# Two attention layers of a decoder as one stream of 64 units each, with the softmax scaling on GpSimd and the query products between the units

## The chip, the cores and the metric

One NeuronCore of a Trainium2 chip runs the whole program. The metric is the device time of one execution in microseconds, 2763.39 us as the median of two runs before the change (2761.65 and 2765.13 us). The engines are TensorE (PE: matrix products and transposes into the eight banks of PSUM), VectorE (DVE), ScalarE (ACT), GpSimd (POOL, which reads and writes SBUF alone) and SyncE (SP, which starts the transfers here). Each runs its own instructions strictly in order, and they wait for each other by semaphores only.

## The reference

A decoder of four layers, each with self-attention, cross-attention and a feed-forward part, twelve sublayers over x of 4 batches x 256 tokens x 256 channels in f32. Two sublayers are rewritten by the change:

```
L1 attention:  q, k, v = x @ Wq, x @ Wk, x @ Wv      16 query heads, 4 key/value heads, 128 wide
               q, k -> q*cos + rotate_half(q)*cos    (the cosine alone, so q' = (q + rotate_half(q))*cos)
               softmax(q k^T / sqrt(128)) v, 256 x 256 scores per head and batch, no mask; then @ Wo
L2 cross:      q = x @ Wq + bq;  k, v = ctx @ Wk + bk, ctx @ Wv + bv    (16 and 4 heads, 128 wide)
               q = rmsnorm(q)*wq, k = rmsnorm(k)*wk   (mean of squares over the 128 of a head)
               softmax(q k^T / sqrt(128) + mask) v, then @ Wo
L0 FFN:        layer norm over the 1024 values gelu(...) of a token, then 8-bit rounding, second product
```

After each sublayer x becomes layernorm(x + result).

## The kernel before

The sublayers run one after another, each in one or more blocks that start with all engines together. Activations lie transposed in SBUF (x_T: channels on partitions, 1024 tokens along). A **unit** is one query head with one batch: 256 x 256 scores. Both L1 and L2 cross have 64 units, and before the change each runs four loops over the key/value heads, each a group of four query heads, 16 units.

The class Attention holds a unit's steps, lines 220 to 345. PE computes scores (L226, two products of 256 columns into one of two banks). DVE takes the row maximum (L232; in L2 one custom instruction adds the mask as well, L243), ACT the exponential with its row sums (L256), DVE the reciprocal of the sums (L264) and the scaled probabilities (L273, `normalise`). PE transposes them (L285, `turn`), ACT copies them out of PSUM (L294), PE multiplies with the values (L304, `values_T`) and DVE copies the result (L340). Units are staggered. In step s PE issues scores(s), values(s-4), turn(s-2), while DVE issues max(s), the scaling of s-1 and the copy of unit s-5. The score, turn and value banks are pairs: scores(u) waits for the exponential of u-2, values(u) for the copy of u-2.

Each group of L1 begins with its projections (L1787 for the q and k of five heads, L1794 for v), two banks in turn, DVE copying each bank with the cosine (L1834, L1837) or plainly (L1840). The weights were turned by two POOL instructions (L1769, L1770). Only then its 16 units run, and the next group starts when the last of them has drained.

L2 cross does the same with more steps. Products (L1992) are copied by ACT with the bias (L2060) and squared (L2062), PE averages the squares by a product with a 128 x 32 matrix (L2000), ACT takes the root (L2051), DVE the reciprocal of 128 x 512 (L2091), PE spreads one row over the partitions (L1981), DVE multiplies q and k by it (L2099). v has its bias as a product of one row (L2012, L2014). A block `l2_cross_counts` of its own runs ahead.

The order of all of this is written out by hand, engine by engine: whoever stands behind a waiting instruction on its engine waits too.

## Time and profile before

| what | value |
| --- | --- |
| median of the runs | 2763.39 us |
| the profiled execution | 2764.71 us, its span 2762.8 us |
| PE, DVE, ACT, POOL busy | 2139.8, 1254.7, 866.4, 310.4 us |
| L1 attention, from 678 us to its output product | 254.4 us |
| L2 cross, from 1602.5 us to its output product | 361.6 us |
| mean granted clock of PE | 0.871 |

A row of the timeline has the start in us from the span's start, the time of the record, engine, line and operation, the tiles written and read, the sizes and how many instructions were merged; in brackets how long the engine had been idle before and who ended it. Records of PE overlap by some 0.1 to 0.2 us, so the distance of two starts is the better length. An f32 product of 512 columns stands as two instructions. The granted clock is 1.00 at 2.4 GHz and 0.50 at 1.2 GHz.

### The profile page before, as it was taken

To read this page: it belongs to the slowest core of one execution; us is meant where nothing else is said; L and a number is where in the kernel's file an instruction comes from. 1 tells how busy PE (TensorE), PEld (TensorE's weight loads), DVE (VectorE), ACT (ScalarE), POOL (GpSimd) and SP (SyncE) were. 2 spreads that over 40 slices of the span, in tenths; PEclk is the share of its full clock that TensorE was granted. 3 is DMA by queue.
4 is the path that set the end of the run, shared out by engine and by line. 5 is a ranking of instruction groups with operands and counts; after the bars stand their busy time and mean duration, and the time that the engine had idled before them with its cause. 6 is when DMAs were issued, how large, how long until landed. Compare 5 with 4: busy or idle time off the path is not lost. (4 is left out here: it accounts for less than half of the span.)

```text
span 2762.8 us, 32044 instructions
## 1 busy us (share of the span) xinstructions
PE 2139.8 (77%) x10593; PEld 1308.6 (47%) x10596; DVE 1254.7 (45%) x3451; ACT 866.4 (31%) x1901; POOL 310.4 (11%) x431
## 2 busy tenths in 40 slices
PE   2888885034998978888438689999979998889987
PEld 0333443012666845445314435654756665544444
DVE  2000896985555435554543634554322123326532
ACT  0000563224334314443342135554212222314421
POOL 0000343211000011110101000000011112010000
PEclk9999666555999988998769889998989999899998
DMA  4221001010000010000101010000001110100000
GB/s 116 52 55 35 1 1 40 0 44 20 12 11 11 0 48 16 16 16 8 21 10 46 1 47 1 11 11 0 0 24 35 34 34 1 10 18 1 1 1 16
DMA packets 99438, 57.14 MB, mean 21 GB/s; under 512 B 64826, under 2 KB 94345, under 8 KB 99018
## 3 DMA queue, kind: packets, MB, share of 16 engines
q1 hardware_dynamic: 83954, 51.71, 6.7%
q10 hardware_dynamic: 15384, 4.13, 0.8%
q8 instruction: 59, 0.97, 0.1%
q14 instruction: 41, 0.34, 0.0%
HBM read 51.95 MB, written 2.82 MB: 20 GB/s over the span
## 5 line engine op out<-in xcount | busy, mean ns | idle before, releaser
L226 PE MATMUL banks<-work 128*128 128x256 f32 (+1 forms) x784 | 234.4, 432 | 69.5 <-POOL work L2671 37.8
L304 PE MATMUL banks<-probs_T,work 128*128 128x256 f32 (+1 forms) x768 | 200.0, 386 | 12.0 <-DVE work L340 11.7
L226 PEld LDWEIGHTS banks<-work 128*128 128x128 f32 (+1 forms) x784 | 154.4, 217 | 105.5 <-issue 55.8
L3246 PE MATMUL banks<-weights_even,x_T 128*128 128x384 f32 x512 | 177.7, 492 | 10.0 <-PEq L3162 10.0
L256 ACT ACTIVATE probs<-masked_scores,neg_max 128x256 f32<-128x256 f32 (+1 forms) x264 | 131.4, 498 | 143.4 <-DVE neg_max L243 142.9
L427 POOL TENSOR_SCALAR norm_rstd<-norm_moments 128x1 f32<-128x1 f32 x96 | 24.2, 252 | 1333.3 <-DVE norm_moments L416 1333.0
L436 ACT ACTIVATE x_T<-banks 128x256 f32<-128x256 f32 x96 | 36.8, 383 | 383.1 <-PE banks L393 381.8
L451 PE MATMUL banks<-weights_odd,work 128*128 128x256 f32 (+1 forms) x656 | 146.8, 383 | 3.9 <-PEq L3619 1.1
L304 PEld LDWEIGHTS banks<-probs_T,work 128*128 128x128 f32 (+1 forms) x768 | 118.9, 171 | 64.4 <-issue 36.1
L727 PE MATMUL banks<-work 9*128 9x512 bf16 x1024 | 137.1, 628 | 0.0
L451 PEld LDWEIGHTS banks<-weights_odd,work 128*128 128x128 f32 (+1 forms) x656 | 124.5, 192 | 22.4 <-issue 5.2
L3316 DVE TENSOR_TENSOR work<-work,banks 128x384 f32<-128x384 f32 x64 | 35.4, 554 | 215.2 <-POOL work L3298 200.3
L285 PE MATMUL banks<-ident,probs 128*128 128x128 f32 x780 | 127.2, 288 | 4.0 <-DVE probs L273 3.2
L727 PE MATMUL banks<-work,weights_odd 9*128 9x512 bf16 x512 | 82.3, 627 | 58.1 <-DMA work<-value_weight_pieces 46.2
L273 DVE TENSOR_SCALAR probs<-probs,inv_sum 128x256 f32<-128x256 f32 x392 | 123.7, 358 | 7.0
L294 ACT ACTIVATE probs_T<-banks 128x512 f32<-128x512 f32 (+1 forms) x196 | 114.0, 582 | 39.1 <-PE banks L285 39.1
L3246 PEld LDWEIGHTS banks<-weights_even,x_T 128*128 128x128 f32 x512 | 94.1, 193 | 63.5 <-issue 12.5
L409 DVE TENSOR_TENSOR x_tok<-banks,x_tok 128x256 f32<-128x256 f32 x64 | 27.1, 423 | 205.9 <-PE banks L451 201.2
L285 PEld LDWEIGHTS banks<-ident,probs 128*128 128x128 f32 x780 | 96.6, 147 | 49.5 <-issue 19.1
L393 PE MATMUL banks<-ident,x_tok 128*128 128x128 f32 x192 | 50.4, 355 | 71.3 <-DVE x_tok L420 67.4
L706 DVE TENSOR_SCALAR work<-banks,weights_even 128x512 f32<-128x512 f32 x4 | 2.7, 742 | 220.0 <-PE banks L727 220.0
L340 DVE COPY work<-banks 128x256 f32 (+1 forms) x192 | 80.5, 419 | 42.6 <-PE banks L304 41.8
(437 smaller groups left out, 4033.9 us busy)
## 6 DMA issues: line engine op xcount, KB each, us to landing
work<-input_pieces SPq DMA_DIRECT2D x144, 48.0 KB
weights_even<-in_L_ffn_w_gate SPq DMA_DIRECT2D x16, 192.0 KB, 2.6
weights_even<-in_L_ffn_w_up SPq DMA_DIRECT2D x16, 192.0 KB, 3.7
weights_even<-in_L_ffn_w_down SPq DMA_DIRECT2D x8, 384.0 KB, 4.5
weights_even<-in_L_ffn_w SPq DMA_DIRECT2D x2, 1024.0 KB
weights_odd<-in_L_attn_Wo SPq DMA_DIRECT2D x1, 2048.0 KB
weights_odd<-in_L_attn_Wq SPq DMA_DIRECT2D x8, 256.0 KB
weights_even<-in_L_xattn_W_o SPq DMA_DIRECT2D x8, 256.0 KB, 2.7
```

The source lines that it names most:

```text
L226: mm = pe.matmul(out[:, qt, 0:n], q[:, qt * P:(qt + 1) * P], k[:, 0:n], start=(i == 0), stop=(i == len(parts) - 1))
L256: last = act.activation(self.probs[:, u % self.PROBS, qt, 0:n], src, ACT.Exp, bias=self.neg_max[:, u % 2, qt:qt + 1], scale=-1.0 if masked ...
L273: last = dve.tensor_scalar(p, p, self.inv_sum[:, u % 8, qt:qt + 1], None, ALU.mult)
L285: mm = pe.transpose(self.turn_bank[u % 2][:, at:at + P], self.probs[:, u % self.PROBS, qt, kt * P:(kt + 1) * P], self.ident[:, :])
L294: act.activation(self.probs_T[:, u % 3, 0:n], self.turn_bank[u % 2][:, 0:n], ACT.Copy).then_inc(self.turn_copied, 1)
L304: mm = pe.matmul(self.value_bank[u % 2][rows, 0:S], w, self.probs_T[:, u % 3, kt * S:(kt + 1) * S], start=(kt == 0), stop=(kt == QT - 1))
L340: dve.tensor_copy(out, self.value_bank[u % 2][rows, 0:S]).then_inc(self.values_copied, 1)
L393: mm = pe.transpose(self.turn_bank[t % 2][:, c * P:(c + 1) * P], self.core.x_tok[:, t, c * P:(c + 1) * P], self.core.ident[:, :])
L436: act.activation(self.core.x_T[:, :, t * P:(t + 1) * P], self.turn_bank[t % 2][:, 0:D].rearrange("p (c t) -> p c t", c=DC), ACT.Copy).then ...
L451: mm = pe.matmul(out, a[:, t * P:(t + 1) * P], w, start=(i == 0 and bias is None), stop=(i == len(rhs_tiles) - 1))
L727: mm = pe.matmul(bank[2 * n + kv][:, :], weights[rows, :], spread_x[rows, i % 2, m, :], start=False, stop=(e == self.IN_TURN - 1))
L3246: mm = pe.matmul(bank[2 * n + s % 2][:, 0:self.W], core.x_T[:, c, t * P:(t + 1) * P], self.w_in[k][:, c, n, :], start=(c == 0), stop=(c == ...
```

## The change

- L1 and L2 cross each run one stream of 64 units. All keys and values (4 heads) are projected ahead. The queries of head 0 (L2: of 0 and 1) come ahead too, the others between the units: in L1 one 512-token half of the next head at the end of every even step, in L2 at the end of the steps 4h-8 and 4h-6.
- `normalise` is split: DVE keeps the reciprocal (`invert_sums`), POOL does the two multiplications (`attn.scale(pool, ...)`).
- L2 no longer multiplies the queries by their norm. The means of squares (q_mean) are copied, transposed to a column per token (turn_means), get the epsilon on DVE and the power -1/2 on POOL; DVE then applies that number to the scores with the mask in one instruction per 128 queries (mask_scores), and takes the row maximum in another. The keys are normalised as before, with both norm weights. The bias of v is added by DVE.
- Weights load in other pieces, and the next sublayer's loads stand behind this one's (L1: behind the second turning of weights, L2: behind the queries of head 7).
- L0 FFN: the Gelu also writes its sums and the mean comes from them; the statistics stay. The two exponent shifts are both -6.375, and L0's first queries take the channel halves in the other order: same instructions.

```diff
     def normalise(self, dve, base, u, causal=False):
         self.invert_sums(dve, base, u)
+        self.scale(dve, base, u, causal)
+
+    def scale(self, dve, base, u, causal=False):
         dve.wait_ge(self.inv_ready, base + u + 1)
...
-    SHIFTS = (-6.5, -6.375)
+    SHIFTS = (-6.375, -6.375)
...
-                    act.activation(hidden[:, t, :], hidden[:, t, :], ACT.Gelu).then_inc(a.sem, 1)
+                    act.activation(hidden[:, t, :], hidden[:, t, :], ACT.Gelu,
+                                   accum_out=self.h_sum[:, t:t + 1]).then_inc(a.sem, 1)
...
 class L1Attention:
             def _(pool):
...
+                for u in range(self.UNITS):
+                    i, rest = divmod(u + 2, self.R * B)
+                    if rest == 0 and 1 <= i < self.HKV - 1:
+                        turn_queries(i + 1)
+                    attn.scale(pool, base, u)
...
             def _(pe):
...
+                for s in range(self.UNITS + attn.VALUES_LAG):
+                    h, b = divmod(s, B)
+                    if s < self.UNITS:
+                        if b == 0:
+                            pe.wait_ge(q_copied, 2 * (h + 1))
+                        attn.scores(pe, base, s, [(q_T[:, h % self.Q_RING, b * S:(b + 1) * S],
+                                                   k_T[:, h // self.R, b * S:(b + 1) * S])])
+                    u = s - attn.VALUES_LAG
+                    if 0 <= u < self.UNITS:
+                        attn.values_T(pe, base, u,
+                                      lambda kt: v[:, u // B // self.R, u % B * QT + kt, :])
+                    if 0 <= s - attn.TURN_LAG < self.UNITS:
+                        attn.turn(pe, base, s - attn.TURN_LAG)
+                    if b % 2 == 0 and h + 1 < self.H:
+                        q_item(pe, h + 1, b // 2)
...
             def _(dve):
...
+                for s in range(self.UNITS + attn.OUT_LAG):
+                    h, b = divmod(s, B)
+                    if s < self.UNITS:
+                        attn.row_max(dve, base, s)
+                    if 0 <= s - 1 < self.UNITS:
+                        attn.invert_sums(dve, base, s - 1)
+                    if b % 2 == 0 and h + 1 < self.H:
+                        rotate_queries(h + 1, b // 2)
+                    u = s - attn.OUT_LAG
+                    if 0 <= u < self.UNITS:
+                        b = u % B
+                        attn.copy_values_T(dve, base, u, attended_T[u // B][:, b * S:(b + 1) * S])
...
 class L2Cross:
+        def heads_at(s, first, step=4):
+            h, rest = divmod(s - first, step)
+            return [h] if rest == 0 and 0 <= h < self.H else []
...
             def _(pe):
...
+                def queries(s):
+                    for h in heads_at(s, -4):
+                        q_mean(h, 1)
+                    for h in heads_at(s, -8):
+                        q_item(h, 0)
+                    for h in heads_at(s, -6):
+                        q_mean(h, 0)
+                        q_item(h, 1)
+                    for h in heads_at(s, -3):
+                        turn_means(h)
...
             def _(act):
...
+                def queries(s):
+                    for h in heads_at(s, -5):
+                        act.wait_ge(q_averaged, 2 * h + 2)
+                        if h >= 1:
+                            act.wait_ge(means_turned, h)
+                        act.activation(means[0:64, :], bank[1][0:64, :], ACT.Copy).then_inc(means_copied, 1)
+                    for half in range(2):
+                        for h in heads_at(s, 2 * half - 9):
+                            square_query(h, half)
...
             def _(dve):
...
+                def queries(s):
+                    for half in range(2):
+                        for h in heads_at(s, 2 * half - 9):
+                            dve.wait_ge(q_squared, 2 * h + half + 1)
+                            dve.tensor_scalar(q_T[:, h % self.Q_RING, spans[half]], bank[0][:, :],
+                                              self.bq[:, h:h + 1], None, ALU.add).then_inc(q_copied, 1)
+                    for h in heads_at(s, -4):
+                        dve.wait_ge(means_turned, h + 1)
+                        dve.tensor_scalar(self.spread_q[:, h % self.Q_RING, :, :],
+                                          bank[1][:, 0:S].rearrange("p (t a e) -> p a t e", t=4, a=2)[:, :, :, 0],
+                                          1e-6, None, ALU.add).then_inc(eps_added, 1)
...
+                for s in range(UNITS + attn.OUT_LAG):
+                    if s < UNITS:
+                        mask_scores(s)
+                    if 0 <= s - 1 < UNITS:
+                        attn.invert_sums(dve, base, s - 1)
+                    if s < UNITS:
+                        row_max(s)
+...
+                        attn.copy_values_T(dve, base, u, attended_T[u // B][:, b * S:(b + 1) * S])
+                    queries(s)
```

`_(pe)`, `_(act)`, `_(dve)` and `_(pool)` are the programs of the four engines; ScalarE's loop calls exp(s), copy_turned(s-2) and queries(s). The first place is VectorE in the units of L1, before the change: maximum, reciprocal, two scalings, value copy.

```order
L232 TENSOR_REDUCE neg_max<-banks 128x2 [waits scores_ready]
L264 RECIPROCAL inv_sum<-row_sum 128x2 [waits probs_ready]
L273 TENSOR_SCALAR probs<-probs,inv_sum 128x256 [waits inverse_sum_ready]
L273 TENSOR_SCALAR probs<-probs,inv_sum 128x256
L340 ISA [waits attended_ready]
L340 COPY work<-banks 128x256
```

The same place now, two steps of it, an even and an odd one (L1874 is rotate_queries):

```order
L232 TENSOR_REDUCE neg_max<-banks 128x2 [waits scores_ready]
L264 RECIPROCAL inv_sum<-row_sum 128x2 [waits probs_ready]
L1874 SCALAR_TENSOR_TENSOR work<-banks,weights_odd 128x512 [waits l1_queries_ready]
L344 COPY work<-banks 128x256 [waits attended_ready]
L232 TENSOR_REDUCE neg_max<-banks 128x2 [waits scores_ready]
L264 RECIPROCAL inv_sum<-row_sum 128x2 [waits probs_ready]
```

The scalings are gone, and in the even step the value copy stands behind the copy of the query half.

The second place is VectorE in the units of L2 now, from the end of a step 4h-9 on (L344 the value copy, L2195 the query copy, L2213 mask_scores, L2220 the maximum, L2199 the epsilon):

```order
L344 COPY work<-banks 128x256 [waits attended_ready]
L2195 TENSOR_SCALAR work<-banks,weights_odd 128x512 [waits l2_cross_queries_squared]
L2213 SCALAR_TENSOR_TENSOR masked_scores<-banks,weights_odd 128x256 [waits probs_ready,l2_cross_query_inverses_ready,scores_ready]
L2213 SCALAR_TENSOR_TENSOR masked_scores<-banks,weights_odd 128x256
L264 RECIPROCAL inv_sum<-row_sum 128x2 [waits probs_ready]
L2220 TENSOR_REDUCE neg_max<-masked_scores 128x2 [waits l2_cross_scores_masked]
L344 COPY work<-banks 128x256 [waits attended_ready]
L2199 TENSOR_SCALAR weights_odd<-banks 128x8 [waits l2_cross_means_turned]
```

And TensorE in the step 4h-8 that goes with it (L2081 is q_mean, L2072 q_item):

```order
L226 MATMUL banks<-work 128x256 [waits probs_ready,l2_cross_queries_copied]
L226 MATMUL banks<-work 128x256
L308 MATMUL banks<-probs_T,work 128x256 [waits attended_copied,turned_probs_copied]
L308 MATMUL banks<-probs_T,work 128x256
L289 MATMUL banks<-ident,probs 128x128 [waits turned_probs_copied,probs_normalised]
L289 MATMUL banks<-ident,probs 128x128 x3
L2081 MATMUL banks<-work,weights_odd 32x512 [waits l2_cross_queries_squared]
L2072 MATMUL banks<-x_T,weights_odd 128x512 [waits l2_cross_queries_copied,l2_cross_queries_squared]
```

The query product that the copy L2195 needs is the last thing of this step, and the scores of this same step are masked on VectorE behind that copy.

## Rows read from the trace of the kernel before

**Rows 1.** Busy time by stretch; columns as in the first row.

```profile
core 0: us, PE busy (x) PEld busy (x) DVE busy (x) ACT busy (x) POOL busy (x), PEclk, DMA share, GB/s
678.00:932.40 254.40, 232.28 (x1056) 166.34 (x1056) 147.78 (x368) 101.90 (x324) 12.28 (x8) 0.97 0.05 15
1602.50:1964.10 361.60, 336.95 (x1280) 198.99 (x1281) 183.98 (x565) 179.07 (x433) 0.12 (x1) 0.90 0.05 13
...
1642.00:1662.00 20.00, 17.20 (x54) 11.22 (x55) 9.79 (x23) 5.82 (x16) 0.00 (x0) 0.52 0.14 39
2640.00:2670.00 30.00, 22.25 (x129) 13.70 (x122) 9.81 (x34) 7.65 (x13) 4.14 (x10) 1.00 0.00 1
```

**Rows 2.** Timeline of PE in L1, the scores of two units in a row.

```profile
723.95 1.03 PE L226 MATMUL banks<-work 128*128 128x256 f32 x4
...
726.12 0.38 PE L226 MATMUL banks<-work 128*128 128x256 f32 x1
```

**Rows 3.** Timeline of DVE beside it: maximum and reciprocal.

```profile
725.02 0.69 DVE L232 TENSOR_REDUCE neg_max<-banks 128x2 f32<-128x512 f32 x1 [0.42 <-PE banks L226]
725.63 0.15 DVE L264 RECIPROCAL inv_sum<-row_sum 128x2 f32<-128x2 f32 x1
```

**Rows 4.** Timeline of PE: the first products of the four groups of L1, and of its output.

```profile
681.52 8.67 PE L1787 MATMUL banks<-x_T,weights_odd 128*128 128x512 f32 x13 [4.08 <-POOL weights_odd L1770]
...
746.58 2.74 PE L1787 MATMUL banks<-x_T,weights_odd 128*128 128x512 f32 x6
...
808.88 3.60 PE L1787 MATMUL banks<-x_T,weights_odd 128*128 128x512 f32 x8
...
870.79 2.74 PE L1787 MATMUL banks<-x_T,weights_odd 128*128 128x512 f32 x6
...
932.46 1.75 PE L451 MATMUL banks<-weights_odd,work 128*128 128x256 f32 x7 [0.89 <-PEq L1751]
```

**Rows 5.** Timeline of DVE: copies of the first query halves of L1's second group.

```profile
748.50 0.69 DVE L1834 SCALAR_TENSOR_TENSOR work<-banks,weights_odd 128x512 f32<-128x512 f32 x1 [1.19 <-PE banks L1787]
750.21 0.69 DVE L1834 SCALAR_TENSOR_TENSOR work<-banks,weights_odd 128x512 f32<-128x512 f32 x1 [1.02 <-PE banks L1787]
```

**Rows 6.** Timeline where PE waits for a value copy: DVE's copy, and PE.

```profile
741.52 0.42 DVE L340 COPY work<-banks 128x256 f32 x1
...
742.08 1.10 PE L304 MATMUL banks<-probs_T,work 128*128 128x256 f32 x4 [0.63 <-DVE work L340]
```

**Rows 7.** Timeline of PE in L2: start, products between two averages, output.

```profile
1604.27 5.96 PE L1992 MATMUL banks<-ctx_T,weights_odd 128*128 128x512 f32 x8 [1.84 <-PEq L1955]
...
1611.81 1.98 PE L1992 MATMUL banks<-x_T,weights_odd 128*128 128x512 f32 x4
...
1614.70 1.98 PE L1992 MATMUL banks<-x_T,weights_odd 128*128 128x512 f32 x4
...
1964.12 2.19 PE L451 MATMUL banks<-weights_odd,work 128*128 128x256 f32 x9 [0.89 <-PEq L1962]
```

**Rows 8.** Timeline of ACT and PE in L2: a square; an exponential; scores that wait for it.

```profile
1614.49 0.68 ACT L2062 ACTIVATE work<-banks,weights_odd 128x512 f32<-128x512 f32 x1
...
1655.48 0.51 ACT L256 ACTIVATE probs<-masked_scores,neg_max 128x256 f32<-128x256 f32 x1
...
1656.62 2.08 PE L226 MATMUL banks<-work 128*128 128x256 f32 x4 [1.80 <-ACT probs L256]
```

**Rows 9.** Groups by line, DVE in L2; busy us, mean ns, idle before.

```profile
L2091 DVE RECIPROCAL work<-work 128x512 f32<-128x512 f32 (+1 forms) x12 | 40.2, 3348 | 95.0 <-ACT work L2051 95.0
...
L2099 DVE SCALAR_TENSOR_TENSOR work<-work,banks 128x512 f32<-128x512 f32 x32 | 22.1, 743 | 9.8 <-PE banks L1981 9.8
```

**Rows 10.** Groups by line and form, POOL over the whole span.

```profile
L3298 POOL TENSOR_TENSOR work<-work 128x384 f32<-128x384 f32 x64 | 52.9, 826 | 245.6 <-ACT work L3279 245.6
L427 POOL TENSOR_SCALAR norm_rstd<-norm_moments 128x1 f32<-128x1 f32 x96 | 24.2, 252 | 1333.3 <-DVE norm_moments L416 1333.0
...
L2515 POOL TENSOR_SCALAR work<-weights_even 96x64 f32<-96x64 f32 x8 | 4.1, 509 | 57.2 <-DMA weights_even<-in_L_xattn_W_qr 35.4 <-POOLq L2556 21.8
```

More of the change, by code:

```diff
@@ L1553, in run @@
         self.stats = work.take(NT, 2, 6)
+        self.h_sum = work.take(NT)
         d = Steps(core.step, scaled=NT, b2=1)
@@ new lines, in q_item @@
+        def q_item(pe, h, half):
+            n = 2 * h + half
+            if half == 0 and h % self.R == 0:
+                pe.wait_ge(q_turned, h // self.R + 1)
+            if n >= 2:
+                pe.wait_ge(q_copied, n - 1)
+            else:
+                pe.wait_ge(k_copied, 2 * self.HKV)
+            w = self.turned[h // self.R % 2]
+            r = h % self.R
+            for c in range(DC):
+                mm = pe.matmul(bank[half][:, :], w[:, c, r * P:(r + 1) * P],
+                               core.x_T[:, c, half * HALF:(half + 1) * HALF], start=(c == 0), stop=(c == DC - 1))
+            mm.then_inc(q_ready, 1)
@@ L1939, in run @@
-        last_batch = batches[-1]
-        def item(n):
-            return ((self.R, *range(self.R))[n // 2], n % 2)
-        def span_of(half):
-            return slice(half * HALF, (half + 1) * HALF)
+        means = work.take(HALF)
+        inverse = [q_T[:, 2, half * HALF:(half + 1) * HALF] for half in range(2)]
+        attended_T = [plain[:, h, :] for h in range(self.H - self.OVERLAID)]
+        attended_T += [k_T[:, g, :] for g in range(2)]
+        attended_T += [v[:, g, :, :].rearrange("p t d -> p (t d)") for g in range(2)]
@@ L1948, in rows_of @@
+        spans = [slice(half * HALF, (half + 1) * HALF) for half in range(2)]
+        K = 2 * self.HKV
         def rows_of(n):
             return slice(32 * (n % 4), 32 * (n % 4) + 32)
[L1951 to L1960 removed]
+        def heads_at(s, first, step=4):
+            h, rest = divmod(s - first, step)
+            return [h] if rest == 0 and 0 <= h < self.H else []
@@ new lines, in q_mean, with turn_means @@
+                def q_mean(h, half):
+                    pe.wait_ge(q_squared, 2 * h + half + 1)
+                    if half == 0:
+                        pe.wait_ge(eps_added, h)
+                    pe.matmul(bank[1][32 * half:32 * half + 32, :], self.mean, squares[:, half, :], start=True,
+                              stop=True).then_inc(q_averaged, 1)
+                def turn_means(h):
+                    pe.wait_ge(means_copied, h + 1)
+                    for j in range(4):
+                        mm = pe.transpose(bank[1][:, 64 * j:64 * j + 64], means[0:64, j * P:(j + 1) * P],
+                                          core.ident[0:64, 0:64])
+                    mm.then_inc(means_turned, 1)
@@ new lines, in exp @@
+                def exp(u):
+                    act.wait_ge(attn.max_ready, base + u + 1)
+                    act.wait_ge(attn.turned, base + max(0, u - 2))
+                    for qt in range(QT):
+                        last = act.activation(attn.probs[:, u % attn.PROBS, qt, :], attn.masked[:, u % 2, qt, :],
+                                              ACT.Exp, bias=attn.neg_max[:, u % 2, qt:qt + 1], scale=1.0,
+                                              accum_out=attn.row_sum[:, u % 2, qt:qt + 1])
+                    last.then_inc(attn.probs_ready, 1)
```

598 lines of the change are left out of this document (300 added, 298 removed).

## The prediction, on record before the changed kernel had run

> **What bounds the kernel now.** The busy time by stretch comes first. In L1 attention PE is busy 232.3 of 254.4 us at a mean granted clock of 0.97, in L2 cross 337.0 of 361.6 us at 0.90 [rows 1]. Both sublayers look bound by PE, and what a change can give back is PE's idle time and PE's slow clock.
>
> The timeline then gives a steady unit. PE's scores start every 2.17 us (723.95 to 726.12) [rows 2], with no gap in between. A 512-token product half (four instructions, 1.72 us from 748.50 to 750.21 with DVE's copy close behind) is PE's too [rows 5]. A group of L1 costs 61.9 us (808.88 to 870.79) [rows 4]: 10 halves are 17.2, the values about 3.7 (half the columns' worth of two halves, with small products), 16 units 34.7, together 55.6. So 6.3 us of each group are ramp, drain and the wait between them. The first group took 65.1 us, 3.2 more, at a start with a slow clock, and it began 4.1 us late behind the turned weights [rows 4]. That is what a single stream removes.
>
> In L2 a product half with its average takes 2.89 us (1611.81 to 1614.70) [rows 7], 0.3 more than six instructions at 0.43: loading the 32-wide weights and back is not hidden. The stage lasts 359.9 us from 1604.27 to 1964.12 [rows 7], 90 per group, where products, averages, values and units make about 72. The rest is the root, the reciprocal of 3.35 us [rows 9], ramps, and a clock that stood at 0.52 from 1642 to 1662 while PE was busy 17.2 of 20 us [rows 1].
>
> **L1, term by term.** PE can start at 678.5 with the values, for which no turned weights are needed (now 681.5). Keys and values are 16 halves: 27.5 us, plus the 3.1 of the slow start: 709.1. Head 0's queries 3.4, their copy 1.0: first scores at 713.5. 64 units at 2.17: 138.7. 30 query halves between them: 51.6.
>
> A new wait comes with them. In an even step DVE's order is maximum, reciprocal, copy of the query half, value copy. The query half is the last thing PE does in this step, so the value copy stands behind it on DVE, and PE's values in the next step wait for that value copy. From PE's last query column: 0.19 until DVE starts [rows 5], 0.6 for the copy, 0.42 for the value copy and 0.14 until PE goes on (741.94 to 742.08) [rows 6] is 1.36 us; PE has only the next scores, 0.87, in that time. So 0.5 us are lost per half, 15 in all. The following maximum, 0.2 late, is covered by the long step.
>
> Ramp and drain once: 4.2 as in the last group (870.79 + 17.2 + 3.7 + 1.0 = 892.7, from there to 931.6 is 38.9, less 34.7) [rows 4], and 0.8 for the slower scaling. Sum: 713.5 + 138.7 + 51.6 + 15 + 5 + 0.9 for the block's end = 924.7 instead of 932.46: **-8 us**. The two weight turnings of POOL fall into even steps, where it is idle for about 3 us; at the two-input rate of 2.15 ns an element (0.826 us for 384) [rows 10] the 1024 elements take 2.2: nothing.
>
> **GpSimd's scaling** has no row of this form. Below: an instruction of one element, 0.25 us. Above: from 0.25 at one to 0.51 at 64 elements [rows 10] is 4.1 ns an element, 1.3 us for 256. Between them lies a two-input instruction of 384 elements at 0.83, which is 0.55 for 256 [rows 10]; it is nearest in length and layout, and one input should cost less. I take 0.5 us, 1.0 for the pair.
>
> The Trainium skill, GPSIMD Engine Reference, section 4.1 (Engine selection), says that elementwise work belongs on VectorE, GpSimd being about twice as slow with two inputs and roughly at line rate with one. By its line rate at 1.2 GHz and the 0.25 us above an instruction would take an estimated 0.46 us and the sum would be 3 us lower. By the rule itself the move would not be made.
>
> **L2, term by term.** Ahead of the units: 8 key halves with averages at 2.89, 8 value tiles at 1.72, 2.4 for the slow start (5.96 us for eight instructions [rows 7] against 3.6), four spread products at a time about 1 us, twice. Twice PE waits for the last value's bias (0.9), the reciprocal 3.35 and a handover: 4.3. Sum 50. Four query halves then follow one another through one bank: 1.72 on PE, 0.19, the square 0.68 [rows 8], 0.04, the copy 0.69, 0.13 make 3.45 each; three and a last 1.7 are 12.
>
> In the units the order is what counts. The square on ACT and the query copy on DVE stand at the end of steps 4h-9 and 4h-7, but PE makes the query product at the end of steps 4h-8 and 4h-6. DVE masks the scores of step 4h-8 behind that copy. So scores that PE has finished at the start of a step wait for the product at its end. Let T be the end of such a product. Copy done at T+1.52 (0.19 + 0.68 + 0.04 + 0.61); mask_scores, two instructions of 0.42 (half the width of the 0.74 of L2099, and start-up) [rows 9], T+2.35; reciprocal 0.1; maximum 0.69 [rows 3], T+3.15; from the exponential's start to PE's next scores 1.14 [rows 8], T+4.3. PE has meanwhile 2.17 us of its own.
>
> First half of a head, T at its even product (step 4h-8): the turn of the unit before waits for the reciprocal at T+2.45 and POOL's 1.0, so 3.7; turn 0.43 and the transposed means 0.5: 4.6. Only then DVE gets the means, adds epsilon (T+4.95), masks (5.8), inverts (5.9); POOL gives PE the next turn at 7.1; with 0.43 and a mean and a product of 2.89 the next product ends at T+10.4. Second half: scores at 4.3, values, turn at 6.0, then 2.89: 9.35. **19.75 us per head**, where PE's own work is 15.0 (4 x 2.17, 2 x 2.89, 0.5). This holds for 14 heads (the queries of heads 2 to 15): 276.5. The last 8 units at 2.3 (DVE's own 0.84 + 0.15 + 0.69 + 0.42 and handovers) and a mean: 19.6. Ramp, drain, block's end: 8. Sum 50 + 12 + 276.5 + 19.6 + 8 = 366. The block ahead is gone (0.9). Net **+5.5 us**.
>
> The clock: PE will be busy three quarters of the time in the loop. From 2640 to 2670 it was busy 22.3 of 30 us and kept 1.00 [rows 1]; from 1642 it stood at 0.52 after narrow products [rows 1]. One such spell ahead of the units, where PE works half the time, costs some 12 us x 0.4: **+5**.
>
> **The rest.** The Gelu's sums add a short read to each of 8 ACT instructions in a loop that DVE paces: 0, at most 2. Shifts and channel order: 0. The later prefetch of the next weights has over 100 us left: 0. Table loads fall from 12 to 1 in L2 and from 4 to 1 in L1, inside ramps that are counted.
>
> 2764.7 of the profiled execution - 8 + 5.5 + 5 = 2767; the median of the runs stands 1.3 below that execution, inside my error, so **2767 us**.
>
> **Rivals.** (F) *The streams stay full*, PE-bound: if PE's queue gets its scores in time in spite of the order, L1 loses its 15 and L2 14 x 4.75 = 66, and the clock term: 2767 - 15 - 66 - 5 = 2681. For it: PE is 93% busy now [rows 1]. Against: DVE and ACT are in order, and the waits are written there. Chance 0.09.
>
> (P) *POOL paces both.* In L2 POOL's pair is on the path five to six times per head (twice in the first half, once in the second when it exceeds 1.3). With 1.3 us an instruction the pair is 2.6, the head 24.3: 14 x 4.6 = 64, the last units 3; in L1 the turn of every even unit comes 0.4 to 0.5 late, 14 us. Total 2848. It decides from 0.95 us an instruction on (2820). For it: the 64-element row. Against: the 384-element row. Chance 0.11. This one ends slower.
>
> (C) *The clock falls in the loop.* Of each head some 9.3 us are PE work on the path (turns, means, products, a score and a value): at 0.5 they take 9.3 more. Five of 14 heads: +46, 2813; all: +130, 2897. For it: rows of a clock at 0.52 in this very stage [rows 1]. Chance 0.12, half of it above 2820.
>
> (H) *Half the waits hold*: an order that slips into a better phase, 10 to 40 us less: 2727 to 2757. Chance 0.15. The forecast itself, 2757 to 2790, has 0.53.
>
> **Range** 2715 to 2838. Two per cent, about what a measurement tells from no change, is 2708 and 2819: faster 0.09, same 0.74, slower 0.17.
>
> **What would show it.** L1's output product 8 us earlier than 254 us after its start; in L1 a wait of PE's values for the value copy of 0.5 us, 30 times. In L2 a period of 19.75 us per four units, PE's turn waiting for POOL's scaling and scores for the exponential; mean clock of the stage about 0.9; POOL's scaling at 0.5 us. Wrong it is if L2 runs four units in 15 us, if a scaling takes over 0.9 us, or if the clock row of the stage falls under 0.8.

## The result and the profile after

The changed kernel takes **2829.9 us** (median of its runs, 2826.9 to 2832.9), against 2763.4 before: a ratio of 1.024, with a 95% interval of 1.019 to 1.030. It is slower beyond the noise; that it is slower by over 2% is likely and not certain. The forecast was 2767 us, so the kernel is 63 us above the point and still inside the range of 2715 to 2838. That it is inside is partly luck: the range went up that far for rivals P and C, and half of the loss came from a wait that the prediction did not have. I gave "slower by over 2%" a chance of 0.17.

The profiled execution took 2832.85 us, its span 2831.1. The prediction's sum for such an execution was 2767.2, so 65.6 us are to be found. The top of the page shows that PE, DVE and ACT work no longer than before, and GpSimd, which got the scaling, 571 us instead of 310. PE is busy 75% of the span.

```profile
span 2831.1 us, 30599 instructions
PE 2136.7 (75%) x10340; PEld 1291.4 (46%) x10340; DVE 1181.9 (42%) x3137; ACT 838.5 (30%) x1869; POOL 571.1 (20%) x705
```

The busy time by stretch answers to [rows 1]. The columns are the stretch in us, its length, the busy time of each engine with its instructions, PE's granted clock, and the DMA's share and rate. The three stretches are L1 attention, L2 up to its first scores, and L2 from there to its output product.

```profile
678.00:927.30 249.30, 233.70 (x960) 157.29 (x961) 95.39 (x232) 106.09 (x330) 129.20 (x138) 0.98 0.05 12
1600.00:1672.00 72.00, 60.64 (x122) 19.59 (x123) 19.98 (x23) 14.16 (x22) 1.78 (x2) 0.84 0.02 8
1672.00:2033.50 361.50, 268.07 (x1000) 166.63 (x998) 143.19 (x364) 131.69 (x365) 141.46 (x143) 0.92 0.03 10
```

L1 is still PE's. In L2's loop PE is busy 268 of 361.5 us, where it was busy 337 of 361.6 in the whole stage before. Where L2 begins and ends is in PE's timeline (start, length, instructions, and in brackets the idle time before and what ended it):

```profile
1600.38 6.25 PE L2032 MATMUL banks<-ctx_T,weights_odd 128*128 128x512 f32 x8 [0.96 <-ACTq L459]
2033.56 6.71 PE L455 MATMUL banks<-weights_odd,work 128*128 128x256 f32 x30 [0.78 <-PEq L1997]
```

These are 433.2 us, where the kernel before has 359.9 [rows 7] and the prediction 366, and 371 with the clock. The list of PE's waits in L2 (who waits for whom: total us, times, longest) names the loss:

```profile
PE banks L308 <- DVE work L344: 82.0, 40, 2.6
PE banks L2056 <- DVE work L2234: 8.1, 2, 4.0
PE banks L289 <- POOL probs L277: 7.8, 5, 3.5
PE banks L226 <- ACT probs L2160: 2.9, 1, 2.9
```

L308 are PE's values, L344 is DVE's value copy, L289 PE's turn, L277 POOL's scaling, L226 the scores, L2056 the spreading of the keys' norm, L2234 its reciprocal. Forty waits for the value copy make 82 us; the prediction had them in L1 at 0.5 us each and had none in L2.

The timeline after one late query product shows how they come about. The product is PE L2072, which ends where the scores L226 start, at 1806.36. L2141 is ACT's square, L2195 DVE's query copy, L2213 the two masks, L264 the reciprocal, L2220 the maximum.

```profile
1804.54 1.98 PE L2072 MATMUL banks<-x_T,weights_odd 128*128 128x512 f32 x4
...
1806.36 1.03 PE L226 MATMUL banks<-work 128*128 128x256 f32 x4
...
1806.56 0.69 ACT L2141 ACTIVATE work<-banks,weights_odd 128x512 f32<-128x512 f32 x1 [3.34 <-PE banks L2072]
...
1807.28 0.75 DVE L2195 TENSOR_SCALAR work<-banks,weights_odd 128x512 f32<-128x512 f32 x1 [5.33 <-ACT work L2141]
1807.95 0.87 DVE L2213 SCALAR_TENSOR_TENSOR masked_scores<-banks,weights_odd 128x256 f32<-128x256 f32 x2
...
1808.73 0.16 DVE L264 RECIPROCAL inv_sum<-row_sum 128x2 f32<-128x2 f32 x1
1808.85 0.69 DVE L2220 TENSOR_REDUCE neg_max<-masked_scores 128x2 f32<-128x512 f32 x1
1808.99 3.79 POOL L277 TENSOR_SCALAR probs<-probs,inv_sum 128x256 f32<-128x256 f32 x4 [4.47 <-DVE inv_sum L264]
1809.45 0.41 DVE L344 COPY work<-banks 128x256 f32<-128x256 f32 x1
...
1810.02 1.70 PE L308 MATMUL banks<-probs_T,work 128*128 128x256 f32 x4 [2.63 <-DVE work L344]
...
1811.51 1.06 PE L289 MATMUL banks<-ident,probs 128*128 128x128 f32 x4
```

DVE idles 5.33 us in front of a query copy whose product does not exist yet. All that stands behind it on DVE is late: the mask, the reciprocal (and with it POOL's scaling), the maximum, the value copy. PE has its scores, and then waits 2.63 us for the value copy. The chain comes out nearly as the prediction wrote it up to DVE's maximum (done at T+3.2 of T = 1806.36; predicted T+3.15); what the prediction left out is the copy behind it. The same row of the next head comes 23.80 us later, where 19.75 were predicted:

```profile
1799.83 1.13 PE L226 MATMUL banks<-work 128*128 128x256 f32 x4
...
1823.64 1.13 PE L226 MATMUL banks<-work 128*128 128x256 f32 x4
```

Between this product and the next, PE's clock is not full all the time. The stretches from the end of this product: the wait, the 4.78 us behind it, and the rest up to the end of the next product, 11.76 us in all.

```profile
1806.36:1810.02 3.66, 1.03 (x6) 0.61 (x4) 2.74 (x7) 1.13 (x3) 1.03 (x2) 1.00 0.59 185
1810.02:1814.80 4.78, 4.78 (x17) 3.91 (x17) 1.71 (x5) 2.81 (x10) 2.63 (x3) 0.64 1.15 333
1814.80:1818.12 3.32, 3.32 (x11) 1.36 (x10) 0.00 (x0) 0.59 (x1) 0.00 (x0) 1.00 0.61 194
```

PE is busy throughout the middle one, at a granted clock of 0.64, a mean of its two levels. Nearly every head of the loop has such a stretch.

GpSimd's scaling answers to [rows 10]. The columns are the group with its count, busy us and mean ns of one, and the idle time before it. It takes 926 ns, where the prediction took 500 and bounded it by 250 and 1300. It is also over the 0.9 us that the prediction named as a sign of being wrong:

```profile
L277 POOL TENSOR_SCALAR probs<-probs,inv_sum 128x256 f32<-128x256 f32 x256 | 234.0, 926 | 309.9 <-DVE inv_sum L264 307.9
```

The Trainium skill, GPSIMD Engine Reference, section 4.1 (Engine selection), has GpSimd roughly at line rate with one input, which the prediction turned into an estimated 0.46 us. This row, 0.93, does not agree with it.

### The profile page after: what moved, and what is told of

Read it like the earlier page. It is cut to its first block and busy times, and to the rows that moved or that the text cites. A ratio compares the mean times of both kernels' runs of the same rounds, so it can differ in the third digit from the quotient of the medians.

```text
span 2831.1 us, 30599 instructions
## 1 busy us (share of the span) xinstructions
PE 2136.7 (75%) x10340; PEld 1291.4 (46%) x10340; DVE 1181.9 (42%) x3137; ACT 838.5 (30%) x1869; POOL 571.1 (20%) x705
## 5 line engine op out<-in xcount | busy, mean ns | idle before, releaser
L277 POOL TENSOR_SCALAR probs<-probs,inv_sum 128x256 f32<-128x256 f32 x256 | 234.0, 926 | 309.9 <-DVE inv_sum L264 307.9
L308 PE MATMUL banks<-probs_T,work 128*128 128x256 f32 (+1 forms) x768 | 213.3, 404 | 95.8 <-DVE work L344 95.7
L226 PE MATMUL banks<-work 128*128 128x256 f32 (+1 forms) x784 | 230.5, 424 | 48.9 <-POOL work L2809 37.8
L226 PEld LDWEIGHTS banks<-work 128*128 128x128 f32 (+1 forms) x784 | 156.2, 214 | 108.8 <-issue 77.4
L308 PEld LDWEIGHTS banks<-probs_T,work 128*128 128x128 f32 (+1 forms) x768 | 127.0, 179 | 160.0 <-issue 136.6
L289 PE MATMUL banks<-ident,probs 128*128 128x128 f32 x780 | 130.6, 293 | 12.7 <-POOL probs L277 11.0
L289 PEld LDWEIGHTS banks<-ident,probs 128*128 128x128 f32 x780 | 97.6, 150 | 57.7 <-issue 18.3
L2195 DVE TENSOR_SCALAR work<-banks,weights_odd 128x512 f32<-128x512 f32 x32 | 24.0, 751 | 187.8 <-ACT work L2141 187.8
L3436 POOL TENSOR_TENSOR work<-work 128x384 f32<-128x384 f32 x64 | 52.9, 827 | 245.1 <-ACT work L3417 245.1
L3395 PE MATMUL banks<-weights_even,work 128*128 128x256 f32 x384 | 94.2, 381 | 4.6 <-ACT work L3424 4.6
```

Of the source, the lines that this page charges most:

```text
L226: mm = pe.matmul(out[:, qt, 0:n], q[:, qt * P:(qt + 1) * P], k[:, 0:n], start=(i == 0), stop=(i == len(parts) - 1))
L277: last = dve.tensor_scalar(p, p, self.inv_sum[:, u % 8, qt:qt + 1], None, ALU.mult)
L289: mm = pe.transpose(self.turn_bank[u % 2][:, at:at + P], self.probs[:, u % self.PROBS, qt, kt * P:(kt + 1) * P], self.ident[:, :])
L308: mm = pe.matmul(self.value_bank[u % 2][rows, 0:S], w, self.probs_T[:, u % 3, kt * S:(kt + 1) * S], start=(kt == 0), stop=(kt == QT - 1))
L3395: mm = pe.matmul(bank[6 + u % 2][:, 0:D], hidden_T[:, u % 2, n * P:(n + 1) * P], self.w_down[k][:, n, :], start=(n == 0), stop=(n == self. ...
L3436: pool.tensor_tensor(g, g, share[:, t, bass.ds((i * 2 + k) * self.G, self.G)].unsqueeze(2) .to_broadcast([P, self.G, self.I]), ALU.mult).t ...
```

## Theory and rivals

**Theory A:** the loss lies in the order of L2's stream. A query copy that stands a step ahead of its product holds up what stands behind it on DVE, and PE meets that as a wait for the value copy. **Rival P:** GpSimd's scaling at 926 ns paces L2, as one of the prediction's rivals had it. **Rival C:** the clock. The experiments start from the changed kernel (where an edit adds lines, the line numbers behind it shift by some), and each stands beside runs of the kernel before on the same chip. "L2 stage" is the time from L2's first product to its output product on PE, "L1 stage" the same from the first value product.

## Experiments

### L1's stream and the rest without L2's

Everything of the change, with the class L2Cross of the kernel before:

```diff
-class L2Cross: ...   # of the changed kernel
+class L2Cross: ...   # of the kernel before
```

> Everything of the change except the class L2Cross, which is that of the kernel before. Theory A (the whole loss arises in the order of L2's stream; L1's stream gains about 5 us, since its output product came at 927.31 us in the changed kernel against 932.46 before): L2 takes its 360 us again, total 2757 to 2761. Rival C (the slower clock, 0.871 as the mean of the changed kernel, comes from the whole program, or L1's stream costs something behind the stage): total 2775 or more. If L1's stream were worth nothing: 2763 to 2766.

Measured: 2762.7 us, a ratio to the kernel before of 0.9987 (0.9975 to 0.9999). That is 2 us above theory A's range, but the kernel before took 2768.6 us on this chip, so the ratio decides: the excess of the changed kernel is gone, and it is L2's. The L1 stage is 248.7 us as in the changed kernel and its output product comes 6.6 us earlier than in [rows 4]:

```profile
925.84 24.41 PE L455 MATMUL banks<-weights_odd,work 128*128 128x256 f32 x112 [0.78 <-PEq L1772]
```

Of that, 3.6 us arrive in the total by the ratio, whose interval allows 0.3 to 6.9. In this profiled run L2's stage, with the code of before, took 364.7 us instead of 359.9. Its clock stood at 0.90 and 0.84 where the same stretches of the kernel before had 0.93 and 0.87 (1700 to 1800, and 1900 to 1964 us):

```profile
1700.00:1800.00 100.00, 94.34 (x340) 53.00 (x339) 45.94 (x141) 48.54 (x114) 0.00 (x0) 0.90 0.03 8
...
1900.00:1964.00 64.00, 59.25 (x260) 42.62 (x259) 39.96 (x136) 30.67 (x88) 0.00 (x0) 0.84 0.00 0
```

The same stretches of the kernel before:

```profile
1700.00:1800.00 100.00, 93.32 (x343) 51.76 (x341) 45.93 (x141) 50.93 (x119) 0.00 (x0) 0.93 0.03 8
...
1900.00:1964.00 64.00, 58.77 (x262) 41.63 (x260) 40.58 (x138) 31.56 (x89) 0.00 (x0) 0.87 0.00 0
```

### L2's order matched to PE's products

```diff
 # ACT
-for h in heads_at(s, -5):           # copy of the means
+for h in heads_at(s, -4):
...
-    for h in heads_at(s, 2 * half - 9):   # square
+    for h in heads_at(s, 2 * half - 8):
 # DVE
-    for h in heads_at(s, 2 * half - 9):   # query copy
+    for h in heads_at(s, 2 * half - 8):
...
-for h in heads_at(s, -4):           # epsilon
+for h in heads_at(s, -3):
```

> The whole change, but in L2's stream ACT's squares and DVE's query copies stand in steps 4h-8 and 4h-6, the steps of PE's query products, ACT's copy of the means in step 4h-4 and DVE's epsilon in 4h-3, each one step later than in the changed kernel. The masks of a step are then ahead of the query copy and wait for no product. Theory A: PE does in a head its own 15 to 16 us instead of 23.8; over 14 heads -110 us, total 2705 to 2735. Rival P (POOL's scaling of 1.85 us a unit is what paces L2; PE's turn waits for it in every unit): at least 4 x 1.85 us are 7.4 us of POOL in a head, beside 15, so by itself it would have to stand in the chain exp, reciprocal, scale, turn of every unit; then the period falls to 20 us at most and the total stays above 2775. Rival C (clock): the period falls but PE's clock drops too, total 2740 to 2775.

Measured: 2720.6 us, 109 less than the changed kernel; ratio to the kernel before 0.984 (0.981 to 0.986). L2's stage is 323.1 us instead of 433.2, a head 15.83 instead of 23.80, and in the loop PE is busy 218 of 228 us at a clock of 0.99:

```profile
1667.00:1895.00 228.00, 217.98 (x891) 134.20 (x890) 127.82 (x324) 116.02 (x327) 124.73 (x126) 0.99 0.05 16
```

The same work, with GpSimd's two instructions per unit still at 923 ns. Rivals P and C expected at least 2740; both fall as what paces L2 by itself: in this order GpSimd's price is hidden, and the clock came back with the order. What share they had in the changed order is seen further down. What PE still waits for in L2:

```profile
PE banks L2056 <- DVE work L2234: 8.1, 2, 4.0
PE banks L308 <- DVE work L344: 6.6, 14, 0.6
PE banks L289 <- POOL probs L277: 4.8, 4, 2.7
```

### The value copy alone moved up

In L2, DVE's value copy one step earlier; masks and query copies stay where the change has them.

```diff
-for s in range(UNITS + attn.OUT_LAG):
+for s in range(UNITS + attn.OUT_LAG - 1):
...
-    u = s - attn.OUT_LAG
+    u = s - attn.OUT_LAG + 1
```

> The whole change, but DVE's value copy of L2's stream stands one step earlier in its order (four steps behind the scores instead of five), and so ahead of the mask and query copy that wait for the product. The order of the query copy and the masks is left as it is. Theory A with its two parts: PE's values no longer wait for the value copy (82 us of waits in 40 places), and what lay beside other waits stays lost; period 22.1 instead of 23.8 us a head, 24 us less: 2800 to 2812. Theory B (the value-copy wait is the whole of the loss, each wait on the path): 82 us less, 2748. Theory D (the wait only hides the wait for the exponential that follows): no difference, 2825 to 2832.

Measured: 2830.9 us (ratio 1.023, 1.021 to 1.025): nothing gained, so the first and second theory of this expectation fall. The waits list of L2 has lost its 82 us, and the entry for GpSimd's scaling has grown from 7.8 us to nearly as much:

```profile
PE banks L289 <- POOL probs L277: 74.9, 32, 3.5
```

The third theory had the right total with the wrong name: what comes next is not the exponential but GpSimd's scaling. In the timeline the copy waits of 2.63 us are now turn waits of 2.62:

```profile
1802.67 1.12 PE L289 MATMUL banks<-ident,probs 128*128 128x128 f32 x4 [2.62 <-POOL probs L277]
...
1814.13 0.66 PE L289 MATMUL banks<-ident,probs 128*128 128x128 f32 x4 [2.61 <-POOL probs L277]
```

### One instruction of GpSimd instead of two

```diff
-for qt in range(QT):
-    p = self.probs[:, u % self.PROBS, qt, 0:n]
-    last = pool.tensor_scalar(p, p, self.inv_sum[:, u % 8, qt:qt + 1], None, ALU.mult)
+p = self.probs[:, u % self.PROBS, :, :]
+pool.tensor_tensor(p, p, self.inv_sum[:, u % 8, :].unsqueeze(2).to_broadcast([P, QT, S]), ALU.mult)
```

> The whole change, but POOL scales each unit of L1's and L2's streams by one tensor_tensor of 128 x 512 elements against the broadcast reciprocals instead of two tensor_scalar of 128 x 256. Theory P1 (a two-input instruction costs POOL the 2.15 ns an element of its 384-element row, so 512 are 1.1 us against 1.85 for the pair): 0.75 us less, five times in each of 14 heads on the path 52 us, or with PE's other waits half of that; total 2775 to 2805, L1 unchanged. Theory P2 (POOL's price lies in the elements, 3.6 ns each, in any form): 1.85 us, total 2825 to 2832.

Measured: 2826.1 us (ratio 1.021, 1.018 to 1.023). The instruction takes 1041 ns where the pair took 1850, as the first theory priced it, and yet only 4 us are gained in the total. L1's stage is 244.4 us instead of 248.7. L2's is 427.5 instead of 433.2, 4 of it in the first two heads of the loop; a head behind them takes 23.80 us as before. In L2 the waits for the value copy are what they were:

```profile
L283 POOL TENSOR_TENSOR probs<-probs,inv_sum 128x512 f32<-128x512 f32 x128 | 133.2, 1041 | 400.6 <-DVE inv_sum L264 400.3
```
```profile
PE banks L314 <- DVE work L350: 82.3, 40, 2.6
```

My expectation of 2775 to 2805 missed. It still took the scaling to be on the path. The total lies in the range of the second theory, whose price for the instruction was wrong.

This run also tells what the clock costs. Two heads in a row, from one transposing of the means to the next, have the same order of work:

```profile
1700.23:1722.35 22.12, 15.74 (x66) 9.59 (x65) 9.04 (x23) 8.76 (x25) 5.76 (x5) 1.00 0.07 24
1722.35:1746.16 23.81, 17.42 (x66) 10.84 (x65) 9.05 (x23) 8.26 (x23) 5.75 (x5) 0.93 0.00 0
```

The first kept the full clock and took 22.12 us, the second had the slow stretch and took 23.81. So 1.7 us of each head of 23.80 are the clock's, and 2.4 us above the prediction's 19.75 are the wait for the value copy.

### Both at once

The last two edits together.

> The whole change with both of the last two edits at once: DVE's value copy of L2's stream one step earlier, and POOL's scaling as one tensor_tensor of 128 x 512. Each alone gave nothing (2831 and 2826 us). Theory A' (behind every late query product two chains run side by side, mask - reciprocal - maximum - value copy to PE's values, and mask - reciprocal - POOL's scaling to PE's turn; each takes 2.6 us beyond PE's own work, so that removing one leaves the other): now the turn's wait shrinks by 0.8 us, from 2.6 to 1.8, in the 28 places of the loop, 22 us: 2803 to 2812. Theory E (a third chain of the same length, to the exponential and PE's next scores, is what sets the period): no difference again, 2823 to 2830.

Measured: 2781.6 us (ratio 1.005, 1.003 to 1.007), 48 us less than the changed kernel, where the two edits alone gave 0 and 4. Behind a late query product two chains run side by side: DVE's maximum and value copy to PE's values, and GpSimd's scaling to PE's turn. Each is about as long, and taking either away leaves the other. The total is under both ranges of the expectation. PE's waits for the scaling did shrink as it said, by 0.81 us in two places of a head, 23 us in the loop. The rest is the clock: with the value copy alone moved up, a head has two slow stretches and stands at 0.86, here at 1.00 or, with one, at 0.92.

```profile
1790.82:1814.72 23.90, 18.66 (x66) 11.64 (x65) 9.05 (x23) 8.25 (x23) 8.92 (x9) 0.86 0.43 123
```

The line is a head of the run with the value copy alone. A head now lasts 19.94 us in seven of twelve cases, at the full clock, and 21.0 in the others, a mean of 20.4. Mask behind query copy, pair of scalings at 1.04 us, no wait for the value copy: these are the very conditions that the prediction assumed for its 19.75. Its chain was right for them: 19.94 us at the full clock. The wait for the scaling in this run:

```profile
1765.60 0.66 PE L295 MATMUL banks<-ident,probs 128*128 128x128 f32 x4 [1.81 <-POOL probs L283]
```

### What the form costs on GpSimd

Two experiments, each on all 256 scalings. The first kernel has a constant instead of the reciprocal of the row's sum, so it leaves out the normalisation:

```diff
-last = pool.tensor_scalar(p, p, self.inv_sum[:, u % 8, qt:qt + 1], None, ALU.mult)
+last = pool.tensor_scalar(p, p, 0.00390625, None, ALU.mult)
```

> The whole change, but POOL multiplies each half of a unit by a constant instead of by the reciprocal of the row's sum (so the rows are not normalised), still two tensor_scalar of 128 x 256. If reading a scalar per partition is what makes an instruction 926 ns: 450 to 600 ns an instruction. If it is the tensor_scalar form or the elements: 900 to 930 ns. The total stays near 2826 either way, since PE's wait for DVE's value copy stands beside POOL's.

Then two tensor_tensor of 256 elements:

```diff
-last = pool.tensor_scalar(p, p, self.inv_sum[:, u % 8, qt:qt + 1], None, ALU.mult)
+last = pool.tensor_tensor(p, p, self.inv_sum[:, u % 8, qt:qt + 1].to_broadcast([P, S]), ALU.mult)
```

> The whole change, but each of POOL's two scalings of 128 x 256 is a tensor_tensor against the broadcast reciprocal. By the 384-element two-input row (826 ns) and the 512-element run (1041 ns), 0.215 us for 128 elements: 256 elements take 0.55 to 0.61 us, which is the value that the prediction took from the row of the two-input form. If the price lies in the short instruction and not in its form: 0.9 us. Total 2824 to 2830 by the two chains side by side.

The group rows of the two kernels:

```profile
L284 POOL TENSOR_SCALAR probs<-probs 128x256 f32<-128x256 f32 x256 | 213.2, 851 | 326.8 <-DVE inv_sum L264 326.8
```
```profile
L284 POOL TENSOR_TENSOR probs<-probs,inv_sum 128x256 f32<-128x256 f32 x256 | 151.4, 612 | 383.1 <-DVE inv_sum L264 383.0
```

With one operand broadcast, the two-input form takes 612 ns for 256 elements, 826 for 384 [rows 10], 1041 for 512: 0.21 us for each 128. The one-input form takes 926 for 256, and 851 with a constant, which is neither of the two ranges expected (450 to 600, 900 to 930): reading the scalar is 75 ns of it and the rest is the form. The totals were 2831.0 and 2820.7 us, one run each, on another chip: the second is 5 us under what one instruction gave and 3 under its expectation's range, which one run of each does not establish.

The trace of the kernel before also has a row of 384 elements with two full operands, which is slower:

```profile
L783 POOL TENSOR_TENSOR work<-work 128x384 f32<-128x384 f32 x64 | 63.8, 997 | 97.5 <-DVE work L955 97.5
```

### L1's value copy ahead of the query copy

L2's matched order, L2's earlier value copy, and in L1:

```diff
-if b % 2 == 0 and h + 1 < self.H:
-    rotate_queries(h + 1, b // 2)
 ...
     attn.copy_values_T(dve, base, u, ...)
+if b % 2 == 0 and h + 1 < self.H:
+    rotate_queries(h + 1, b // 2)
```

> The whole change with three edits of order and none of work: in L2's stream squares, query copies, means copy and epsilon one step later (matched to PE's products) and DVE's value copy one step earlier, and in L1's stream DVE's value copy ahead of the copy of the query half. Theory A: against the matched order alone (2720.6) L1 loses its 9.3 us of waits for the value copy and L2 its last 6.6: 2703 to 2708. Rival (those short waits only move: PE's next scores then wait for the exponential instead): 2716 to 2721.

Measured: 2707.5 us (ratio 0.979, 0.977 to 0.980). The L1 stage is 233.8 us instead of 248.7, 14.9 less, though the waits list of the changed kernel names only 9.3:

```profile
PE banks L308 <- DVE work L344: 9.3, 27, 0.3
```

The prediction put these waits at 0.5 us each for 30 query halves, 15 us, and 14.9 it is. The list understates it: it has 0.34 us a time, while PE's values start 0.50 us later than they would without the wait. L2's stage hardly moved (322.3 against 323.1): there the value copy's 6.6 us went over to GpSimd, which PE now waits for 11.5 us in 18 places. So theory A's total is met by L1's larger gain, and for L2 the rival was right, with GpSimd in place of the exponential.

### The best combinations, and the scaling on DVE

L2's order matched, L1's value copy first, and the scaling in one instruction of GpSimd:

> The whole change with L2's order matched to PE's products, L1's value copy ahead of the query copy, and POOL's scaling as one tensor_tensor in both streams (1.04 us a unit instead of 1.85). Theory A (POOL's price is hidden once the masks are not behind the query copy, PE waits 4.8 us for it in L2): 2705 to 2712. Theory P (POOL at 1.85 us still costs PE 0.1 to 0.3 us a unit that the waits list does not show): 0.8 us x up to 64 less, 2680 to 2700.

Measured: 2698.2 us (ratio 0.976, 0.974 to 0.978), under theory A's 2705 to 2712 and inside theory P's 2680 to 2700. L1's stage is 228.7 us, 5.1 less than with two instructions, so there GpSimd's price did cost PE. L2's is 319.0 instead of 323.1, but its steady head is unchanged (15.84 and 15.83 us); 3 of the 4 us are in the first head of the loop.

The same without the last edit, and L2's scaling on DVE as in the kernel before (GpSimd's call is taken out there):

```diff
-attn.invert_sums(dve, base, s - 1)
+attn.normalise(dve, base, s - 1)
```

> The whole change with L2's order matched and L1's value copy ahead of the query copy, but L2's scaling back on DVE as in the kernel before (two instructions of 0.31 to 0.35 us ahead of the maximum). Theory A (PE paces at 15.83 us a head, DVE is then busy 28.8 + 8 of 50 us, the maximum comes 0.65 us later and is mostly covered): 2710 to 2718. Theory P (POOL is what paces): under 2700. Theory V (DVE's later maximum holds up the next scores in every unit whose mask stands behind the query copy, 28 x 0.65): 2728 to 2735.

Measured: 2725.3 us (ratio 0.985, 0.983 to 0.987). L2's stage is 339.0 us against 323.1 with the scaling on GpSimd, a head 17.03 against 15.83, and the value copy is late again:

```profile
PE banks L308 <- DVE work L344: 23.9, 33, 2.0
```

That lies between theory A's 2718 and theory V's 2728. In this order GpSimd's slow instruction is the better place: what stands on DVE is in front of the maximum and the value copy. A scaling on DVE behind the maximum was not run. The Trainium skill, GPSIMD Engine Reference, section 4.1 (Engine selection), says that elementwise work belongs on VectorE. For this stream the two L2 stages say otherwise by 16 us.

All edits together:

> All edits together: L2's order matched to PE's products, the value copy one step earlier in L2 and ahead of the query copy in L1, POOL's scaling as one tensor_tensor of 128 x 512 in both. Against the kernel without the earlier value copy in L2 (2698.2 us, where PE still waits 6.6 us for it in 14 places, and 2.3 for POOL): those 6.6 us go, 2689 to 2694. Rival (the short waits move to POOL's scaling, as they did with two instructions, 11.5 us in 18 places): 2696 to 2700.

Measured: **2687.3 us, a ratio to the kernel before of 0.971 (0.968 to 0.973)**; it beats both kernels. L2's stage is 307.8 us and a head 15.02, which is PE's own work as the prediction summed it (15.0). From 1670 to 1850 us PE is never idle:

```profile
1670.00:1850.00 180.00, 180.00 (x768) 117.79 (x767) 108.44 (x276) 97.49 (x277) 69.07 (x60) 1.00 0.07 20
```

Here the earlier value copy is worth 11 us (2698.2 to 2687.3; the expectation had 2689 to 2694), where with two scalings it was worth one in L2. The steady heads are 15.83 us with neither edit, 15.77 with the earlier copy, 15.84 with one scaling and 15.02 with both: again a pair of waits of which only both together can go.

## Why the prediction was right or wrong

**L1, -8 us: mechanism right, 2.6 us too early.** PE starts at 678.60 (predicted 678.5), first scores at 714.35 (713.5), output product at 927.31 (924.7; before 932.46). The wait of PE's values behind the query copy was forecast at 15 us in all, and removing it gave 14.9. GpSimd at 926 ns costs L1 4.3 us more than one instruction of 1041 ns, by the two stages 248.7 and 244.4; this is the step "0.8 for the slower scaling". PE's listed waits for it (3.3 us, four times) are all in the stream's ramp and drain, at 720.87, 728.58, 922.25 and 924.05 us. So the weight turnings on GpSimd, which stand in the loop, cost nothing there, as forecast.

**GpSimd's scaling at 0.5 us: wrong, 0.93.** The prediction took 0.55 from the row of the two-input form, and that form measures 0.61. The step that failed is "one input should cost less". The prediction set the point from which rival P decides at 0.95 us; in proportion to its own 81 us at 1.3, 0.95 gives about 2813 and not 2820, and the runs do not bear the point out. In the changed kernel 0.93 cost L2's steady head nothing, but only because the other chain is as long. With the value copy out of the way, the heads take 23.90 us at 0.93 and 19.94 or 21.0 with one instruction of 1.04: the mechanism of rival P was there, hidden behind another.

**L2 ahead of the units, 50 + 12 us: 72.0 measured.** Ten us too few, five of which the term of the clock had. The granted clock there was 0.84. Besides the start, these stretches ran slow: eight instructions in 6.4 us where 3.4 is usual, query products of 3.8 and 3.4 us instead of 2.0, and an average of 1.9 instead of 1.0. By these records the clock took with the start some 9.6 us here, against 2.4 + 5 in the prediction. And the queries' means are transposed ahead of the units too, where the next average then waits 1.34 us; the 12 us left that out. This is read from the trace, and no run took this part by itself.

```profile
1627.37 6.42 PE L2032 MATMUL banks<-ctx_T,weights_odd 128*128 128x512 f32 x8
...
1654.37 3.78 PE L2072 MATMUL banks<-x_T,weights_odd 128*128 128x512 f32 x4
...
1669.61 1.02 PE L2081 MATMUL banks<-work,weights_odd 128*32 128x512 f32 x2 [1.34 <-DVE weights_odd L2199]
```

**L2's heads at 19.75 us: the step that failed.** They take 23.80, and 14 x 4.05 is 57 of the 65.6 us. The chain product, square, query copy, mask, reciprocal, maximum ran as written. But "first scores at 4.3, values, turn at 6.0" lets PE do its values as soon as it reaches them. In DVE's order the value copy is last in the step, behind the same query copy, mask and maximum. The prediction had seen this for L1, and did not ask it again for L2. PE's next values come at T+3.66 (1810.02), and the turn a little behind. With either the value copy or the scaling as it is, a head takes 23.8 or 23.9 us; with both removed 20.4. At the full clock the late value copy makes the head 22.12 us, so it is 14 x 2.4, 33 us of the 57.

**The clock, +5: mis-sized.** The prediction had one slow spell ahead of the units and none in the loop, since PE had kept 1.00 from 2640 to 2670 us while busy 22.3 of 30. The loop stood at 0.92, with a slow stretch in nearly every head: 14 x 1.7, about 24 us of the 57. So a part of rival C came about. Its sign, a clock row of the stage under 0.8, was not met, and its price for a whole head at the lower level, 9.3 us, was not paid: the stretch is 4.78 us long at 0.64. **The rest, 0:** with L2 of the kernel before, the Gelu's sums, the shifts and the channel order leave the total at 0.9987 of before. That is where L1's gain would put it, so what they cost together is within a few us.

Sum: 2.6 + 57 + 5 + about 1 is 65.6. (The prediction's own sum for L2 comes to +5.3 and not +5.5.) Of its signs of being wrong one was met, the scaling of over 0.9 us, and the expected period of 19.75 us was not found. **Rival F** (streams full, 2681 us) describes what the order was a step away from: matched to PE's products the stream is full, and with all edits it gives 2687.

## What to carry to other kernels

Where an in-order engine holds a copy for a product that is issued a step later, list everything behind that copy in its order and, for each, who waits for it: every one is a chain of its own, and chains of nearly equal length hide one another. A list of waits names only the chain that ends last; that an edit gives nothing does not clear what it removed, and the two edits have to be tried together. When two engines' written orders are offset against each other by steps, match the offsets first: it cost no work here and gave 109 us. And where a stream has gaps, do not take PE's work at the full clock's price: here the slow stretches were two fifths of the loss in the heads. Look at the clock of single heads, as the mean over the stage (0.92) hides it.

## What was not expected of the hardware

- On GpSimd a two-input instruction with a broadcast operand is faster than the one-input one for the same elements: 612 against 926 ns for 128 x 256, and 1041 for 128 x 512 in one instruction against 1852 in two.
- A constant instead of a scalar per partition saves 75 ns of the 926.
- A power over 128 x 8 elements takes GpSimd 1.66 us (16 times), where one over 128 x 1 takes 0.59 (96 times in the same trace), so about 0.15 us for each further element:

```profile
L2015 POOL TENSOR_TENSOR weights_odd<-weights_odd,minus_half 128x8 f32<-128x8 f32 x16 | 26.6, 1663 | 69.3 <-DVE weights_odd L2199 69.3
```

- Of two neighbouring heads with the same work and nearly the same gaps, one kept a clock of 1.00 (PE busy 15.74 of 22.12 us) and one stood at 0.93. PE's busy share of a stretch does not tell its clock in these traces: 0.92 at 268 of 361.5 us, but 1.00 at 15.91 of 19.94, and 0.84 at 59.25 of 64 in the first experiment.
